# A spiral scan and two attention layers: logarithm in two pieces, and how data enter and leave the arena

### Which function is being tuned?

```
for layer in (L0, L3):               # first and last of four
    for cell in spiral_path(32 x 32):    # 1024 cells, one after the other, for 64 pictures
        local = g[:, cell]               # 128 channels
        neigh = mean of the 2 to 4 neighbour cells
        y = tanh(concat(local, neigh) @ w1 + b1) @ w2 + b2      # w1 is 256 x 256
        g[:, cell] = local + y * w_y
for layer in (L1, L2):               # between them, per picture
    q, k, v = x @ Wq + bq, x @ Wk + bk, x @ Wv + bv             # 16, 16, 128 channels
    x = x + gamma * softmax(q @ k.T) @ v                        # 1024 x 1024; L2 without gamma
```

### What does the change do?

GpSimd works out the logarithm in two blocks of six small instructions, one in step 2 and one in step 3, in place of one of twelve. The scan weights are issued from ScalarE's queue. The first chunks are cut smaller (levels 0-1, 2-5, 6-7, 8 and on), levels from 114 on are joined to chunk ENDING, and the initial loads go in the order in which their cells are first read, four for A, four for B, then the rest. The first four images of the attention stage are loaded up to level chunk ENDING-1 during the scan, and ScalarE copies their last two chunks from the arena. Each finished image of the second layer is read back to the arena by two DMAs of its own (ScalarE copies the last one straight from SBUF), in place of the chunk loads over 32 pictures, which stood at job 116 for A and after the last job for B.

```diff
-WINDOW = 5 * CHUNK - 16
+TAIL = 114
+WINDOW = 452
...
-    first = [0, 2]
-    for lv in range(2, LEVELS):
+    first = [0, 2, 6, 8]
+    for lv in range(8, TAIL):
...
-EARLY = JOBS - 12
...
+def wait_loaded(engine, n, g, k, loaded, refilled, last_filled):
+
+    if n == 0 or k not in FIRST_LOADS:
+        engine.wait_ge(loaded[g][k], 16 * (n + 1))
+    else:
+        engine.wait_ge(refilled[g], 32 * (IMAGES - (g == B)))
+        if g == B:
+            engine.wait_ge(last_filled, 2)
...
+FIRST_LOADS = sorted((k for k in range(NC) if not earlier_tenants(k)),
+                     key=lambda k: (min(FIRST_READ[chunk_cells(k)]), -chunk_size(k) if k else -CELLS))
+KEPT = sum(chunk_size(k) for k in FIRST_LOADS if k != ENDING)
+OPEN = STARTS[CHUNKS[ENDING - 1]]
...
+        def load_first_images():
+
+            for k in range(ENDING - 1):
+                sp.wait_ge(stored[A][k], 16)
+            for i in range(DEEP):
+                sp.dma_start(x[i][:, 0:OPEN], inner[0][i, :, 0:OPEN]).then_inc(x_in[i], 16)
+
+        def refill(i):
+
+            if is_job(i) and job_layer(i) == LAYERS - 1 and i < JOBS - 1:
+                g, b = i // (LAYERS * IMAGES), job_image(i)
+                sp.wait_ge(out_stored[i % DEEP], 16 * (i // DEEP + 1))
+                first = PLACES[0]
+                sp.dma_start(arena[:, b, first:first + KEPT], inner[LAYERS][b, :, 0:KEPT]).then_inc(refilled[g], 16)
+                sp.dma_start(arena[:, b, chunk_places_of(ENDING)], inner[LAYERS][b, :, chunk_cells(ENDING)]
+                             ).then_inc(refilled[g], 16)
...
-            load_scan_weights(0)
-            first_loads(0, A)
-            load_scan_weights(1)
-            first_loads(0, B)
+            for part in (FIRST_LOADS[:4], FIRST_LOADS[4:]):
+                for g in (A, B):
+                    for k in part:
+                        load(0, g, k)
...
+                        refill(j - 1)
...
-                if j == EARLY:
-                    first_loads(1, A)
             for b in range(DEEP):
                 sp.wait_ge(out_stored[b], 16 * (JOBS // DEEP))
-            first_loads(1, B)
             follow(1)
...
                 split_probs(j, 2 * s + 1)
                 if s == 2:
                     log_sums(j + 1)
+                if s == 3:
+                    shift_values(j + 1)
...
+        def fill_first_images():
+
+            for i in range(DEEP):
+                for k in (ENDING - 1, ENDING):
+                    nc.scalar.activation(x[i][:, chunk_cells(k)], arena[:, i, chunk_places_of(k)], ACT.Copy
+                                         ).then_inc(x_tail, 1)
+
+        def fill_last_picture():
+
+            i = JOBS - 1
+            first = PLACES[0]
+            act.wait_ge(out_ready, 2 * i + 1)
+            nc.scalar.activation(arena[:, job_image(i), first:first + KEPT], x[i % DEEP][:, 0:KEPT], ACT.Copy
+                                 ).then_inc(last_filled, 1)
+            act.wait_ge(out_ready, 2 * i + 2)
+            nc.scalar.activation(arena[:, job_image(i), chunk_places_of(ENDING)], x[i % DEEP][:, chunk_cells(ENDING)],
+                                 ACT.Copy).then_inc(last_filled, 1)
+
+        load_scan_weights(0)
+        load_scan_weights(1)
```

More of the change, by code:

```diff
@@ L76 @@
 CHUNK = 96
-WINDOW = 5 * CHUNK - 16
+TAIL = 114
+WINDOW = 452
 def chunk_levels():
-    first = [0, 2]
-    for lv in range(2, LEVELS):
+    first = [0, 2, 6, 8]
+    for lv in range(8, TAIL):
         if STARTS[lv + 1] - STARTS[first[-1]] > CHUNK and lv > first[-1]:
             first.append(lv)
-    return first + [LEVELS]
+    return first + [TAIL]
 CHUNKS = chunk_levels()
@@ L93, in chunk_cells @@
 def chunk_cells(k):
-    return slice(STARTS[-1], CELLS) if k == ENDING else slice(STARTS[CHUNKS[k]], STARTS[CHUNKS[k + 1]])
+    return slice(STARTS[TAIL], CELLS) if k == ENDING else slice(STARTS[CHUNKS[k]], STARTS[CHUNKS[k + 1]])
 def chunk_size(k):
@@ L340, in network @@
     shrink = [sb(f"shrink{n}", [P, MT]) for n in range(2)]
-    ratio, excess, square, slope, bend, log_sum = (sb(n, [P, MT]) for n in
-                                                   ("ratio", "excess", "square", "slope", "bend", "log_sum"))
+    ratio, excess, square, slope, log_sum = (sb(n, [P, MT]) for n in ("ratio", "excess", "square", "slope", "log_sum"))
     shift = [sb(f"shift{n}", [P, 2 * MT], F32R) for n in range(2)]
@@ L369, in network @@
     scan_weights_ready = sem("scan_weights_ready")
+    refilled, last_filled, x_tail = [sem(f"refilled{g}") for g in range(GROUPS)], sem("last_filled"), sem("x_tail")
     loaded = [[sem(f"loaded{g}_{k}") for k in range(NC)] for g in range(GROUPS)]
@@ L418, in store @@
                          arena[:, PICTURES[g], chunk_places_of(k)]).then_inc(stored[g][k], 16)
[L420 to L430, removed]
         def load_heads():
@@ L445, in load_heads @@
             sp.dma_start(gamma_col[:], t["L1_conv_gamma"].to_broadcast([P, 1])).then_inc(heads_in, 16)
+        def load_first_images():
[11 more added lines that the diff above has]
+                             ).then_inc(refilled[g], 16)
         def load_image(i):
-            if not is_job(i):
+            if not is_job(i) or i < DEEP:
                 return
@@ L455, in load_image @@
                 sp.wait_ge(out_stored[e % DEEP], 16 * (e // DEEP + 1))
-            elif i % IMAGES == 0:
+            elif i == DEEP:
+                for k in (ENDING - 1, ENDING):
+                    sp.wait_ge(stored[A][k], 16)
+            elif i == LAYERS * IMAGES:
                 for k in range(NC):
-                    sp.wait_ge(stored[i // (LAYERS * IMAGES)][k], 16)
+                    sp.wait_ge(stored[B][k], 16)
             sp.dma_start(x[i % DEEP][:], inner[job_layer(i)][job_image(i), :, :]).then_inc(x_in[i % DEEP], 16)
@@ L490, in place_shift @@
                                  shift_row[i % 2][:, cells_of]).then_inc(shift_placed[i % 2], 16)
[L492 to L495, removed]
         def follow(n):
@@ L504, in follow @@
                     (store if what == "store" else load)(n, g, k)
+                if (n, what, k) == (0, "store", ENDING - 2):
+                    load_first_images()
         with nc.allow_non_contiguous_dma(reason="small weight columns"):
-            load_scan_weights(0)
-            first_loads(0, A)
-            load_scan_weights(1)
-            first_loads(0, B)
+            for part in (FIRST_LOADS[:4], FIRST_LOADS[4:]):
+                for g in (A, B):
+                    for k in part:
+                        load(0, g, k)
             load_heads()
@@ L550, in late_sums @@
                 for k in first_chunks(lv, FIRST_READ):
-                    pool.wait_ge(loaded[g][k], 16 * (n + 1))
+                    wait_loaded(pool, n, g, k, loaded, refilled, last_filled)
             if lv >= 2:
@@ L577, in log_sums @@
                 return
-            s, y, e = total[i % 2], guess[i % 2], shrink[i % 2]
-            high, low = shift[i % 2][:, 0:MT], shift[i % 2][:, MT:2 * MT]
             turn = LOG_TURNS * i
             pool.wait_ge(shrink_ready, i + 1)
-            nc.gpsimd.tensor_tensor(ratio[:], e[:], s[:], ALU.mult).then_inc(log_turn, 1)
+            nc.gpsimd.tensor_tensor(ratio[:], shrink[i % 2][:], total[i % 2][:], ALU.mult).then_inc(log_turn, 1)
             pool.wait_ge(log_turn, turn + 1)
             nc.gpsimd.tensor_scalar(excess[:], ratio[:], -1.0, None, ALU.add).then_inc(log_turn, 1)
+            nc.gpsimd.tensor_tensor(log_sum[:], top[i % 2][:], guess[i % 2][:], ALU.subtract).then_inc(log_turn, 1)
@@ new lines, in log_sums, with shift_values @@
+            pool.wait_ge(log_turn, turn + 3)
+            nc.gpsimd.tensor_tensor(square[:], excess[:], excess[:], ALU.mult).then_inc(log_turn, 1)
+            nc.gpsimd.tensor_scalar(slope[:], excess[:], -0.25, 1.0 / 3.0, ALU.mult, ALU.add).then_inc(log_turn, 1)
+            pool.wait_ge(log_turn, turn + 5)
+            nc.gpsimd.tensor_tensor(slope[:], slope[:], excess[:], ALU.mult).then_inc(log_turn, 1)
+        def shift_values(i):
+            if not is_job(i):
+                return
+            turn = LOG_TURNS * i + 6
+            high, low = shift[i % 2][:, 0:MT], shift[i % 2][:, MT:2 * MT]
+            pool.wait_ge(log_turn, turn)
+            nc.gpsimd.tensor_scalar(slope[:], slope[:], -0.5, None, ALU.add).then_inc(log_turn, 1)
+            nc.gpsimd.tensor_tensor(log_sum[:], log_sum[:], excess[:], ALU.subtract).then_inc(log_turn, 1)
@@ L585, in log_sums @@
             pool.wait_ge(log_turn, turn + 2)
-            nc.gpsimd.tensor_tensor(square[:], excess[:], excess[:], ALU.mult).then_inc(log_turn, 1)
-            nc.gpsimd.tensor_scalar(slope[:], excess[:], 1.0 / 3.0, -0.5, ALU.mult, ALU.add).then_inc(log_turn, 1)
+            nc.gpsimd.tensor_tensor(slope[:], slope[:], square[:], ALU.mult).then_inc(log_turn, 1)
+            pool.wait_ge(log_turn, turn + 3)
```

(26 more changed lines are left out.)

### Where does the old version spend its time?

One profiled execution on the slowest core, in us unless ns is written; L12 is line 12 of the kernel. 1 busy time (PEld: TensorE's weight loads), 2 busy tenths in 40 slices (PEclk: granted clock), 3 DMA queues, 4 the chain that ended last, 5 costly groups with the idle time before them and its releaser, 6 DMA issues.

```text
span 4769.6 us, 56934 instructions
## 1 busy us (share of the span) xinstructions
PE 4486.8 (94%) x17064; PEld 2312.6 (48%) x17064; DVE 3579.9 (75%) x6748; ACT 2850.4 (60%) x5225; POOL 2278.8 (48%) x3972
## 2 busy tenths in 40 slices
PE   5999996999999999999999999999999798999997
PEld 2456754444444444444444444444444343446754
DVE  3888876777777777777777777777777574888876
ACT  1223322777777777777777777777777574223322
POOL 3454431455555555555555555555555455454431
PEclk7999998899999999999999999999999899999998
DMA  9569415111111111111111111111111515379625
GB/s 155 54 74 127 91 31 56 48 57 57 57 57 57 52 53 55 57 57 56 57 57 57 53 54 54 55 57 57 57 57 57 108 53 96 36 75 127 86 53 45
DMA packets 496962, 309.85 MB, mean 65 GB/s; under 512 B 443408, under 2 KB 446736, under 8 KB 496656
## 3 DMA queue, kind: packets, MB, share of 16 engines
q1 hardware_dynamic: 496656, 306.21, 32.7%
HBM read 137.34 MB, written 135.27 MB: 57 GB/s over the span
## 4 chain that ended last, share of the span: by engine, by line
PE 69%; POOL 14%; DVE 6%; issue 6%; SPq 2%; DMA 1%; ACT 1%; DVEq 0%; POOLq 0%; ACTq 0%
PE psum L983 14%; PE psum L925 9%; PE psum L916 8%; PE psum L906 8%; PE psum L954 7%; POOL probs_low L571 7%; PE psum L991 4%; PE psum L967 4%; PE psum L989 3%; PE psum L988 3%; PE psum L1024 3%; PE psum L1002 3%; PE psum L1011 3%; SPq L411 1%; DVE shared L711 1%
## 5 line engine op out<-in xcount | busy, mean ns | idle before, releaser
L571 POOL TENSOR_TENSOR probs_low<-shared,probs_high 128x512 fp32r<-128x512 f32 x1024 | 1307.9, 1277 | 1387.9 <-DVE probs_high L786 1387.9
L748 DVE TENSOR_REDUCE top<-psum 128x1 f32<-128x1024 f32 x1024 | 1253.5, 1224 | 596.8 <-PE psum L967 596.6
L852 ACT ACTIVATE shared<-psum 128x512 f32<-128x512 f32 x2048 | 1108.9, 594 | 376.0 <-PE psum L954 375.8
L857 ACT ACTIVATE psum<-psum,top 128x1024 f32<-128x1024 f32 x1024 | 1114.3, 1088 | 311.0 <-DVE top L748 311.0
L983 PE MATMUL psum<-shared 128*128 128x512 f32 x2048 | 1127.4, 632 | 3.3 <-DVE x L805 0.7
L842 ACT ACTIVATE shared<-psum,b_col 128x320 f32<-128x320 f32 (+10 forms) x744 | 413.3, 566 | 1101.5 <-PE psum L916 1086.5
L562 POOL TENSOR_TENSOR shared<-arena 128x32 f32<-128x32 f32 (+6 forms) x1230 | 570.6, 494 | 870.4 <-PE psum L916 802.6
L988 PE MATMUL psum<-probs_high,v_high 128*128 128x512 f32 x1024 | 813.1, 794 | 0.0
L906 PE MATMUL psum<-arena,w_own 128*128 128x320 f32 (+12 forms) x1672 | 543.3, 453 | 42.2 <-DMA arena<-x_cells 38.3
L916 PE MATMUL psum<-shared,w_sum 128*128 128x320 f32 (+10 forms) x1488 | 529.4, 478 | 42.1 <-POOL shared L562 28.4
L786 DVE CAST probs_high<-shared 128x512 fp32r<-128x512 f32 x1024 | 538.8, 526 | 21.3 <-ACT shared L852 21.3
(11 more groups left out here) (71 smaller groups left out, 4094.8 us busy)
## 6 DMA issues: line engine op xcount, KB each, us to landing
x<-layer_out SPq DMA_DIRECT2D x128, 512.0 KB, 3.2
layer_out<-x SPq DMA_DIRECT2D x128, 512.0 KB, 2.6
q<-q SPq DMA_DIRECT2D x256, 128.0 KB, 2.3
arena<-x_cells SPq DMA_DIRECT2D x8, 1520.0 KB, 10.4
layer_out<-arena SPq DMA_DIRECT2D x8, 1520.0 KB, 19.3
arena<-layer_out SPq DMA_DIRECT2D x8, 1520.0 KB, 10.7
y_cells<-arena SPq DMA_DIRECT2D x8, 1520.0 KB, 20.4
arena<-x_cells SPq DMA_DIRECT2D x4, 1504.0 KB, 18.8
```

The costliest lines, as they stand in the source:

```text
L571: nc.gpsimd.tensor_tensor(probs_low[n % 2][:], probs[u % PROBS], probs_high[n % 2][:], ALU.subtract).then_inc(probs_split, 1)
L748: nc.vector.reduce_max(top[i % 2][:, m:m + 1], rows_ps[m % 2][:], AX_X, negate=True).then_inc(row_max, 1)
L852: nc.scalar.activation(probs[u % PROBS], keys_ps[u % 2], ACT.Exp).then_inc(probs_ready, 1)
L857: nc.scalar.activation(rows_ps[m % 2][:], rows_ps[m % 2][:], ACT.Exp, bias=top[i % 2][:, m:m + 1], accum_out=total[i % 2][:, m:m + 1]).the ...
```

### What were the times without the change?

| | before |
|---|---|
| time, median of 3 (lowest to highest) | 4778.52 us (4757.96 to 4780.98) |
| profiled execution: time | 4771.76 us |
| profiled execution: span | 4769.6 us |
| TensorE (PE) busy | 4486.8 us, 94% |
| VectorE (DVE) busy | 3579.9 us, 75% |
| ScalarE (ACT) busy | 2850.4 us, 60% |
| GpSimd (POOL) busy | 2278.8 us, 48% |
| PE idle in 4000 to 4050 us | 13.8 of 50 us, granted clock 0.86 |
| PE idle in 780 to 900 us | 43.2 of 120 us, granted clock 0.70 |
| PE idle in 0 to 60 us | 49.1 of 60 us |

### What was expected?

The prediction took TensorE to bound the kernel. Its terms, 85 + 25 + 20 + 12 + 12 + 3 = 157 us less, gave 4621 us, with a range of 4585 to 4685 us.

### What happened to the run time?

Faster: a run takes 3.9% less time than it did.

| | before | after |
|---|---|---|
| time, median (lowest to highest), same series of runs | 4778.23 us (4757.96 to 4780.98) | 4586.36 us (4584.22 to 4587.71) |
| ratio, 95% interval | | 0.9607 (0.958 to 0.9633) |
| span of the profiled execution | 4769.6 us | 4583.0 us |
| PE busy | 4486.8 us, 94% | 4434.2 us, 97% |

What follows compares the result with a forecast made beforehand.

Steps and rivals of the forecast that it cites:

- The logarithm, 85 us: Attention stage: two blocks fit POOL's idle time, removing nearly all of TensorE's 0.7 us wait in each of 128 jobs.
- The image that came 25.5 us late, 25 us: Attention stage: small reads per image replace A's chunk loads that hold SyncE's queue, giving back 25 us.
- The start, 20 us: Kernel start: with needed chunks first, group B's first chunk lands near 38 to 42 us, not 61.1; 20 us less.
- The first transition, 12 us: After the first scan: ScalarE's copies allow an earlier start, but the query exchange queues behind last stores; 12 of 21 us.
- The second transition, 12 us: Before the second scan: store, issue and 10.9 us of landing go, while POOL's sums for B follow A's; 12 us less.
- The end, 3 us less: At the kernel's end: two fewer stores save 3 us.
- The strongest way to a slower kernel: Attention jobs: second block delays split and shift, TensorE waits 1.7 us per job, about 4830 us; slower by over 0.5%: 0.02.

### Why was the prediction right, and where its terms were off?

4621 us (4585 to 4685) was forecast and 4586.36 us measured: faster, at the lower edge of the range. That the total stayed inside it, by 1.4 us, is in part luck: the logarithm gave up to 39 us more than its term, and the first transition and the end gave 16 us less than theirs. The main cause of the measured outcome is the logarithm of the row sums, which now stands in two blocks of six instructions on GpSimd instead of one of twelve. Alone in the kernel before, that took 103 us off (4758.15 to 4654.93 us), more than half of the whole; put back alone in the changed kernel, one block cost 110 us (4696.28 against 4586.36 us).

- *The logarithm, 85 us.* The mechanism was right: the block of 3.4 us made a split of the probabilities late, and TensorE waited for it once per job; each half fits beside the splits. The size was too small. It was worked out from the idle time in the wait rows, 0.73 us per job. From the start of one step to the start of the next the loss was 1.00 us (3.41 against 2.41 us), since idle time is counted from a modelled end that lies 0.17 us behind the time at which the next product could start, and the late product itself delays its successor by 0.1 us. Between the profiles before and after a job is 0.97 us shorter, 124 us in all. In two later profiles with one block (it put back into the changed kernel, and the kernel before with its chunk loads spread) a job lost only 0.82 us, 105 us in all, which fits the 103 and 110 us.
- *The image that came 25.5 us late, 25 us.* Right: the wait is gone after the change, and with the seven chunk loads merely spread over seven jobs the kernel before took 29 us less. With the logarithm the attention stage is 148.7 us shorter, against 110 forecast.
- *The start, 20 us.* Right, and a little small: group B's first load lands at 35.7 us, not 61.1, and the first product that needs it comes 25.4 us earlier.
- *The first transition, 12 us.* The row energies come only 4.7 us sooner. This term was too large. That the exchange of query halves queues behind the last stores was foreseen, how long was not: TensorE has its projections done early and then waits 20.4 us for the exchange. The new last chunks, 38 and 28 cells, hold SyncE's queue until 781.5 us and land in 24 us, and the exchange's own issue then takes 9.1 us. With the last chunk cut to 32 cells, this wait fell to 4.7 us.
- *The second transition, 12 us.* Right: 12.8 us. ScalarE's copy of the last image takes the place of store, issue and landing.
- *The end, 3 us less.* This step failed, in sign: 6.1 us more. It reasoned that two stores fewer behind the last product are less to wait for. But the last stores land in 24.1 us where those of before took 14.7. With the last chunk cut to 32 cells, so that its runs in DRAM begin and end at multiples of 64 bytes and those of the chunk before it end at one, they land in 5.8 us, from the last product to the end it is 8.3 us in place of 29.2, and the kernel takes 4538.36 us.

The strongest way to a slower kernel, that the logarithm's second block would delay the next split and the turn of the shift, did not happen. That split starts right at the block's end, but the slack ahead of TensorE holds it; TensorE's wait rows have one wait of 0.2 us for the shift.

### What carries over to other kernels?

A chain of tiny instructions on a helper engine, which does not bound the kernel by its busy time, can still cost once per iteration if it stands as one block ahead of work that the bounding engine needs; cut it where the engine is idle anyway. Price such a wait by the distance from start to start with and without it, not by the idle time alone. When chunks are cut anew, look at where their runs begin and end in DRAM, and at the last store above all: it is waited for in full, and everything issued behind it waits too.

### What did the runs show of the hardware?

- **Stores in short runs go by where the runs begin and end.** A store here is 4096 runs. With no other transfer of the kernel under way when it was issued, one in runs of 384 bytes that began and ended at multiples of 64 bytes landed in 7.0 us, runs of 380 and 200 bytes with one end at a multiple took 12.3 and 10.3 us, and runs of 380 and 152 bytes with neither took 16.3 and 15.9 us. By the median of the stores for A and B in the second scans, runs of 128 to 384 bytes with both ends at multiples landed in 5 to 12 us, and runs with one end or neither at a multiple in 14.6 us or more. Waits for stores ahead are part of some: of the 24.1 us of the 112-byte runs, and of the 14.7 us of the 64-byte runs in the kernel before, which have both ends at multiples. No border here lies at a multiple of 32 bytes but not of 64, so the traces don't tell these two apart. The Trainium skill, on the page "DMA: Bandwidth & Descriptors", section "Specifications", says that below 512 B the DMA engines read, modify and write. The slow stores may be such; the runs here add that stores of 128, 256 and 384 bytes at multiples of 64 bytes, also below that size, were not slow.
- **A cast on VectorE that meets a split on GpSimd waits for it.** Timelines of POOL and of DVE in the kernel before:

```profile
2016.78 1.28 POOL L571 TENSOR_TENSOR probs_low<-shared,probs_high 128x512 fp32r<-128x512 f32 x1
```

```profile
2017.24 1.10 DVE L786 CAST probs_high<-shared 128x512 fp32r<-128x512 f32 x1
2018.64 0.75 DVE L805 SCALAR_TENSOR_TENSOR x<-psum,bv_col,x 128x512 f32<-128x512 f32 x1 [0.31 <-PE psum L991]
2019.31 1.22 DVE L748 TENSOR_REDUCE top<-psum 128x1 f32<-128x1024 f32 x1
2020.45 0.27 DVE L778 COPY turned<-psum 16x128 f32<-16x128 f32 x1
2020.65 0.40 DVE L786 CAST probs_high<-shared 128x512 fp32r<-128x512 f32 x1
```

  The cast begins while the late split runs and ends at 2018.34, 0.28 us after the split's end at 2018.06; by itself it takes some 0.42 us. The mean of all casts was 526 ns before and is 417 ns after. The Trainium skill, on the page "SBUF — State Buffer", section "SBUF: two separate sides", says that a GpSimd instruction and a VectorE instruction in a two-port mode, or with two SBUF inputs against a GpSimd instruction that reads SBUF, lock one shared pair of ports, held for a whole instruction by the one that starts first. The end of the cast just behind that of the split agrees with this. That this also lengthened TensorE's wait wasn't tried by itself.
- **One block, two prices.** From the start of the block to the start of the next split it is mostly 3.6 us in the first profile of before (on average 3.58 from 2000 to 2600 us) and mostly 3.4 us in the two later profiles with one block (3.42 and 3.43). The difference lies at one of the twelve instructions, the product of slope and square, whose successor starts on average 0.52 us behind it in the one and 0.33 in the others. The loss in TensorE's waited step differs by as much, 1.00 and 0.84 us. An estimate from this, 128 times 0.16 us, is 20 us, as much as lies between the two series of the kernel before (4778 and 4758 us). Why an execution takes the one or the other is open.
